# Experts for the two chosen rows of each token, by slots, in place of every expert for every token

### What is the reference?

```python
scores = jax.nn.softmax((xt @ gate_w.T).astype(jnp.float32), axis=-1)
top_vals, top_idx = lax.top_k(scores, TOP_K)                 # TOP_K = 2 of 8
combine = jnp.sum(jax.nn.one_hot(top_idx, N_EXPERTS) * top_vals[..., None], axis=1)

def body(acc, p):
    W1, B1, W2, B2, W3, B3, c = p
    h = jax.nn.silu(xt @ W1 + B1) * (xt @ W3 + B3)
    return (acc + c[:, None] * (h @ W2 + B2), None)
y, _ = lax.scan(body, zeros, (w1, b1, w2, b2, w3, b3, combine.T))
z = (jax.nn.silu(xt @ sw1 + sb1) * (xt @ sw3 + sb3)) @ sw2 + sb2   # shared expert
x = x + y + z
```

### What does the change do?

The host's arrays and all other stages stay. The eight routed experts no longer see all tokens. The routing counts, with a triangular matmul, which place each of the 1024 choices has among those of its expert. Each expert has one tile of 128 slots, and seven more tiles go to the experts that need them, whose numbers are read at run time by the loading queue. An array of slots in HBM is filled with zeros, and GpSimd scatters the normed rows to it with eight indirect DMAs. There are 19 units of 128 rows: four of the shared expert (all tokens, while the routing is under way) and 15 tiles of slots. A unit is computed rows by columns: `up` gives 128 rows by 512 hidden columns for w1 and for w3, `turn_hidden` transposes them, `down` gives 128 rows by 512 columns. Biases come in as one more matmul of a product. Every one of the 15 tiles has its own set of three matrices, loaded and split again where an expert has more than one tile: 16 sets with the shared one. All low parts are made by VectorE. Results go to a second array in HBM; at the end eight indirect DMAs gather them, and VectorE adds the two of each token times their weights.

```diff
--- before.py
+++ after.py
-def experts(nc, stage, norm, x, xT_hi, xT_lo, ident, before, gate, w1, w3, w2, b1, b3, b2):
+def experts(nc, stage, norm, x, xn, xT_hi, xT_lo, ident, before, gate, w1, w3, w2, b1, b3, b2):
     NR = NE - 1
+    MORE = 7
+    SHARED = NT
+    UNITS = SHARED + NR + MORE
+    SETS = 1 + NR + MORE
...
-        raw = [m.sb(f"raw{i}", [P, KT, D]) for i in range(3)]
-        w_hi = [m.sb(f"w_hi{i}", [P, KT, D], F32R) for i in range(3)]
-        w_lo = [m.sb(f"w_lo{i}", [P, KT, D], F32R) for i in range(3)]
-        b1_sb, b3_sb, b2_sb = m.sb("b1", [P, NE, KT]), m.sb("b3", [P, NE, KT]), m.sb("b2", [NE, D])
+        to_slots = nc.dram_tensor(f"{stage}_to_slots", ((NR + MORE) * P, D), F32).ap()
+        of_slots = nc.dram_tensor(f"{stage}_of_slots", ((NR + MORE) * P, D), F32).ap()
+        RAW, XS = 4, 2
+        raw = [m.sb(f"raw{i}", [P, KT, D]) for i in range(RAW)]
+        w_hi = [m.sb(f"w_hi{i}", [P, 2, KT, D], F32R) for i in range(3)]
+        w_lo = [m.sb(f"w_lo{i}", [P, 2, KT, D], F32R) for i in range(3)]
+        bias = m.sb("bias", [S, 3, D], F32R)
+        picks = m.sb("picks", [S, SETS, P], F32R)
+        pick = m.sb("pick", [S, SETS])
...
+        def set_of(u):
+            return max(0, u - SHARED + 1)
+        mats = [(0, 0), (0, 1), (0, 2)]
+        for u in range(2, UNITS):
+            mats += [(u - 1, i) for i in (0, 1) if u - 1 < SETS] + [(u - 2, 2)] * (0 < u - 2 < SETS)
+        nth = {mat: n for n, mat in enumerate(mats)}
...
+        def load(sp, n):
+            w, i = mats[n]
+            if n >= RAW:
+                sp.wait_ge(w_ready, n - RAW + 1)
+            if w == 0:
+                e = NR
+            elif w <= NR:
+                e = w - 1
+            else:
+                if i == 0:
+                    sp.wait_ge(owner_ready, 1)
+                e = sp.value_load(owner_i[0:1, w - NR - 1:w - NR], min_val=0, max_val=NR - 1)
+            sp.dma_start(raw[n % RAW][:, :, :], weights[i][e]).then_inc(w_loaded[n % RAW], 16)
+        def high(act, w, i):
+            n = nth[w, i]
+            act.wait_ge(w_loaded[n % RAW], 16 * (n // RAW + 1))
+            if w >= 2:
+                act.wait_ge((up1_done, up3_done, down_done)[i], SHARED + w - 2)
+            act.activation(w_hi[i][:, w % 2, :, :], raw[n % RAW][:, :, :], ACT.Copy).then_inc(w_hi_ready, 1)
+        def low(dve, w, i):
+            n = nth[w, i]
+            dve.wait_ge(w_hi_ready, n + 1)
+            dve.tensor_tensor(w_lo[i][:, w % 2, :, :], raw[n % RAW][:, :, :], as_f32(w_hi[i][:, w % 2, :, :]),
+                              ALU.subtract).then_inc(w_ready, 1)
...
+            load(sp, 3)
+            sp.wait_ge(constant, 1)
+            every = to_slots.rearrange("(j p) d -> p j d", p=P)
+            sp.dma_start(every, zeros.unsqueeze(1).to_broadcast([P, NR + MORE, D])).then_inc(zeroed, 16)
+            for n in range(RAW, len(mats)):
+                load(sp, n)
...
+            def gate_up(u):
+                act.wait_ge(up1_done, u + 1)
+                act.wait_ge(h_ready, u)
+                act.activation(gated[:, :], ps_u[:, 0, :], ACT.Silu).then_inc(gated_ready, 1)
+            def slots_high(u):
+                act.wait_ge(x_turned, u - SHARED + 1)
+                act.activation(sT_hi[:, :, :], ps_x[:, :].rearrange("p (k c) -> p k c", c=P), ACT.Copy).then_inc(sT_hi_ready, 1)
+            def hidden_high(u):
+                act.wait_ge(h_turned, u + 1)
+                act.activation(hT_hi[:, :, :], ps_h[:, :].rearrange("p (k c) -> p k c", c=P), ACT.Copy).then_inc(hT_hi_ready, 1)
+            def outputs(u):
+                n = u - SHARED
+                act.wait_ge(down_done, u + 1)
+                if n == 0:
+                    act.wait_ge(zeroed, 16)
+                if n >= 2:
+                    act.wait_ge(y_stored[n % 2], 16 * (n // 2))
+                act.activation(ys[:, n % 2, :], ps_y[:, u % 2, :], ACT.Copy).then_inc(y_ready, 1)
...
+            for u in range(UNITS):
+                gate_up(u)
+                if 1 <= u - 1 < SETS:
+                    high(act, u - 1, 0)
+                if SHARED <= u + 1 < UNITS:
+                    slots_high(u + 1)
+                hidden_high(u)
+                if 1 <= u - 1 < SETS:
+                    high(act, u - 1, 1)
+                if u - 1 >= SHARED:
+                    outputs(u - 1)
+                if 1 <= u - 2 < SETS:
+                    high(act, u - 2, 2)
...
-            low(pool, 0, 1)
-            with pool.Fori(0, NE - 1) as e:
-                low(pool, e, 2)
-                low(pool, e + 1, 0)
-            low(pool, NE - 1, 2)
+            def load_rows(u):
+                n = u - SHARED
+                if n >= XS:
+                    pool.wait_ge(x_turned, n - XS + 1)
+                pool.dma_start(xs[:, n % XS, :], to_slots[n * P:n * P + P, :]).then_inc(xs_loaded[n % XS], 16)
+            def store_rows(u):
+                n = u - SHARED
+                pool.wait_ge(y_ready, n + 1)
+                pool.dma_start(of_slots[n * P:n * P + P, :], ys[:, n % 2, :]).then_inc(y_stored[n % 2], 16)
+            pool.wait_ge(pick_ready, 1)
+            for w in range(SETS):
+                if w == NR + 1:
+                    pool.wait_ge(pick_ready, 2)
+                pool.tensor_copy(picks[:, w, :], pick[:, w:w + 1].to_broadcast([S, P])).then_inc(picks_ready, 1)
+                if w == NR:
+                    pool.wait_ge(slots_ready, 1)
+                    pool.wait_ge(zeroed, 16)
+                    for t in range(NT):
+                        for c in range(2):
+                            pool.indirect_dma_start(to_slots[:, :], bass.IndirectOffsetOnAxis(slot_i[:, c, t:t + 1], 0),
+                                                    xn[:, t, :], None).then_inc(scattered, 16)
+            pool.wait_ge(scattered, 16 * 2 * NT)
+            for u in range(SHARED, SHARED + XS):
+                load_rows(u)
+            for u in range(SHARED, UNITS):
+                if u + XS < UNITS:
+                    load_rows(u + XS)
+                store_rows(u)
+            for s in range(2):
+                pool.wait_ge(y_stored[s], 16 * ((NR + MORE + 1 - s) // 2))
+            pool.wait_ge(w_ready, len(mats))
+            for t in range(NT):
+                for c in range(2):
+                    pool.indirect_dma_start(raw[c][:, t, :], None, of_slots[:, :],
+                                            bass.IndirectOffsetOnAxis(slot_i[:, c, t:t + 1], 0)).then_inc(gathered[t], 16)
...
+            def hidden(u):
+                dve.wait_ge(gated_ready, u + 1)
+                dve.wait_ge(up3_done, u + 1)
+                dve.tensor_tensor(h[:, :], ps_u[:, 1, :], gated[:, :], ALU.mult).then_inc(h_ready, 1)
+            def slots_low(u):
+                dve.wait_ge(sT_hi_ready, u - SHARED + 1)
+                dve.tensor_tensor(sT_lo[:, :, :], ps_x[:, :].rearrange("p (k c) -> p k c", c=P), as_f32(sT_hi[:, :, :]),
+                                  ALU.subtract).then_inc(sT_ready, 1)
+            def hidden_low(u):
+                dve.wait_ge(hT_hi_ready, u + 1)
+                dve.tensor_tensor(hT_lo[:, :, :], ps_h[:, :].rearrange("p (k c) -> p k c", c=P), as_f32(hT_hi[:, :, :]),
+                                  ALU.subtract).then_inc(hT_ready, 1)
+            def add_shared(u):
+                dve.wait_ge(down_done, u + 1)
+                dve.tensor_tensor(x[:, u, :], x[:, u, :], ps_y[:, u % 2, :], ALU.add).then_inc(x_shared, 1)
...
+            choose()
+            choose_two()
+            low(dve, 0, 2)
+            for u in range(UNITS):
+                hidden(u)
+                if u == 1:
+                    give_slots()
+                if SHARED <= u + 1 < UNITS:
+                    slots_low(u + 1)
+                if 1 <= u - 1 < SETS:
+                    low(dve, u - 1, 0)
+                hidden_low(u)
+                if 1 <= u - 1 < SETS:
+                    low(dve, u - 1, 1)
+                if 1 <= u <= SHARED:
+                    add_shared(u - 1)
+                if 1 <= u - 2 < SETS:
+                    low(dve, u - 2, 2)
+            dve.wait_ge(x_shared, NT)
             for t in range(NT):
...
+                dve.wait_ge(gathered[t], 32)
+                dve.scalar_tensor_tensor(out=x[:, t, :], in0=raw[0][:, t, :], scalar=part[:, 0, t:t + 1], in1=x[:, t, :],
+                                         op0=ALU.mult, op1=ALU.add).then_inc(x_first, 1)
+                dve.wait_ge(x_first, t + 1)
+                dve.scalar_tensor_tensor(out=x[:, t, :], in0=raw[1][:, t, :], scalar=part[:, 1, t:t + 1], in1=x[:, t, :],
+                                         op0=ALU.mult, op1=ALU.add).then_inc(x_ready, 1)
...
+            def biased(ps, w, i, first):
+                if first:
+                    pe.wait_ge(bias_ready, i + 1)
+                    pe.wait_ge(picks_ready, w + 1)
+                return pe.matmul(ps, picks[:, w, :], bias[:, i, :], start=False, stop=True)
```

(203 more changed lines are left out.)

124 lines of the change are left out of this document (72 added, 52 removed).

### What did one profiled run look like?

The page is one execution under the profiler, slowest core; times in us unless marked ns, Lnnn a source line. Parts: engine busy times, 40 slices in busy tenths (PEclk is TensorE's granted clock), DMA queues, the critical chain, the costliest instruction groups (busy, mean ns, idle before and its releaser), DMA issues. The chain is left out here.

```text
span 1880.5 us, 32055 instructions
## 1 busy us (share of the span) xinstructions
PE 1713.0 (91%) x13456; PEld 1339.0 (71%) x13456; DVE 924.2 (49%) x1601; ACT 626.7 (33%) x950; POOL 295.8 (16%) x125
## 2 busy tenths in 40 slices
PE   6997789999985999999999999999977999995877
PEld 3446668888765787878888787878765777773555
DVE  3225563343433554546464655545544845524655
ACT  2224343332323253334344343525243312221232
POOL 0004022231202000000000000000001523323741
PEclk9998989999997999999999999999987999996788
DMA  9943033132115021211212130303003222215400
GB/s 351 370 154 101 18 124 131 67 112 89 67 49 146 1 71 37 69 39 54 54 36 71 28 80 18 89 1 96 16 2 108 95 85 74 68 35 158 145 16 23
DMA packets 82710, 157.40 MB, mean 84 GB/s; under 512 B 10113, under 2 KB 45569, under 8 KB 76946
## 3 DMA queue, kind: packets, MB, share of 16 engines
q1 hardware_dynamic: 82578, 155.49, 26.1%
HBM read 154.43 MB, written 1.05 MB: 83 GB/s over the span
## 5 line engine op out<-in xcount | busy, mean ns | idle before, releaser
L1546 PE MATMUL cross_ps_r<-cross_T_hi,kv_wk_hi 128*128 128x400 f32 (+1 forms) x512 | 185.3, 362 | 14.7 <-ACT cross_keys L1357 7.8
L1440 DVE CUSTOM_DVE_ANT_0 cross_pr<-cross_ps_s,cross_mask 128x400 f32<-128x400 f32 (+2 forms) x256 | 134.8, 571 | 92.3 <-PE cross_ps_s L1566 91.9
L1546 PE MATMUL cross_ps_r<-cross_T_lo,kv_wk_hi 128*128 128x400 f32 (+1 forms) x512 | 178.3, 348 | 0.0
L1546 PE MATMUL cross_ps_r<-cross_T_hi,kv_wk_lo 128*128 128x400 f32 (+1 forms) x512 | 178.0, 348 | 0.0
L1555 PE MATMUL cross_ps_r<-kv_wv_hi,cross_T_hi 128*128 128x512 f32 (+1 forms) x416 | 170.0, 409 | 0.0
L1555 PE MATMUL cross_ps_r<-kv_wv_hi,cross_T_lo 128*128 128x512 f32 (+1 forms) x416 | 163.9, 394 | 0.0
L1555 PE MATMUL cross_ps_r<-kv_wv_lo,cross_T_hi 128*128 128x512 f32 (+1 forms) x416 | 163.9, 394 | 0.0
L1357 ACT ACTIVATE cross_keys<-cross_ps_r,cross_bk 128x400 f32<-128x400 f32 (+1 forms) x128 | 76.0, 595 | 246.3 <-PE cross_ps_r L1546 246.3
L1376 ACT ACTIVATE cross_pT<-cross_ps_r 128x512 f32<-128x512 f32 (+1 forms) x192 | 92.3, 514 | 159.3 <-PE cross_ps_r L1578 158.6
L1430 DVE TENSOR_TENSOR cross_vals<-cross_ps_r,cross_bv 128x512 f32<-128x512 f32 (+1 forms) x104 | 71.6, 689 | 144.0 <-PE cross_ps_r L1555 141.4
L1578 PE MATMUL cross_ps_r<-all_ident,cross_pr 128*128 128x128 f32 (+1 forms) x832 | 120.2, 283 | 14.6 <-DVE cross_pr L1456 9.2
(11 more groups left out here) (257 smaller groups left out, 3321.7 us busy)
## 6 DMA issues: line engine op xcount, KB each, us to landing
moe_raw<-in_w SPq DMA_DIRECT2D x27, 1024.0 KB, 5.0
ctx_raw_T<-in_ctxT SPq DMA_DIRECT2D x24, 1024.0 KB, 14.2
kv_raw_T<-in_ctxT SPq DMA_DIRECT2D x48, 400.0 KB
ctx_rows_first<-in_ctxN SPq DMA_DIRECT2D x8, 1024.0 KB, 9.8
att_raw_v<-in_a_wv SPq DMA_DIRECT2D x8, 1024.0 KB, 6.3
att_raw_o<-in_a_wo SPq DMA_DIRECT2D x16, 512.0 KB, 4.3
kv_raw_T<-in_ctxT SPq DMA_DIRECT2D x16, 402.0 KB
cross_mask<-in_mask SPq DMA_DIRECT2D x16, 400.2 KB, 4.8
```

The costliest lines, as they stand in the source:

```text
L1440: dve.tensor_tensor_reduce(pr[:, h, cols], ps_s[:, h, 0:CHV[c]], neg[:, cols], 1.0, LOW, ALU.add, ALU.max, cmax[:, h, c:c + 1]).then_inc(m ...
L1546: mm = pe.matmul(ps_r[:, at, 0:CHW[c]], w, t, start=(k == 0 and n == 0), stop=(k == KT - 1 and n == 2))
```

### What were the times without the change?

| what | value |
|---|---|
| time, median of 3 (lowest to highest) | 1886.22 us (1885.13 to 1886.64) |
| the profiled execution, its time | 1882.27 us |
| its span | 1880.5 us |
| granted TensorE clock, mean | 0.949 |
| TensorE busy | 1713.0 us (91%) |
| VectorE / ScalarE / GpSimd busy | 49% / 33% / 16% |
| highest DMA rate in a slice of 47 us | 370 GB/s |
| DMA moved | 157.40 MB |

### What was predicted before the run?

The prediction took TensorE to bound the expert stage. With 15 slot tiles at 10.8 us, the stage would end near 486 us instead of 556, 70 us less, a few given back for the clock: 1820 us, range 1792 to 1852.

### Did it help?

Run time went down by 2.4%.

| what | before | after |
|---|---|---|
| time, median of 4 | 1886.25 us | 1839.73 us (1834.86 to 1842.62) |
| ratio | | 0.9758 (95% interval 0.9743 to 0.9772) |
| the profiled execution, its time | 1882.27 us | 1842.62 us |
| its span | 1880.5 us | 1840.9 us |
| granted TensorE clock, mean | 0.949 | 0.936 |

The kernel is 46.5 us faster. The stage lost 44.9 us.

The account below looks back on a forecast made before the run.

Parts of the forecast that it names:

- Nine experts of 144 matmuls are 292 us of the 310 us: Expert stage before: TensorE matmuls starting every 0.22 us fill 292 of 310 us between routing (246) and last addition (556).
- 10.8 us for each of the 15 slot tiles, 162 us: Slot tiles: TensorE needs about 10 us a unit, VectorE 9, ScalarE 8.3, transfers 9.9; 10.8 us taken, 162 us.
- The first slot tile's up-projection near 301 us: Ahead of the tiles: choice and slot numbers, eight scatters, a reload and shared units put its start near 301 us.
- Last down-projection 5 us, then about 15 us for store and gathers, then additions: Behind the tiles: 5 us, then store and eight gathers with nothing to hide under, about 15 us guessed, then last additions.
- VectorE makes a low part in 2.29 us once GpSimd is idle: Weight splitting in a unit: three low parts on VectorE at 2.29 us each with GpSimd idle, 4.7 us otherwise.
- The strongest way to lose: GpSimd takes 5 us or more per indirect DMA and contention stretches units over 15 us; kernel near 1925 us; slower 0.05.
- given back 4 us for the clock: Off the stage's 70 us saving, a few us were given back for a lower granted clock where TensorE waits.
- the 556 us from which it counted: End of the expert stage before, at its last addition; the forecast put the new end near 486 us, 70 us less.

### Why was the prediction right in direction and 20 us too low?

The forecast was 1820 us, 66 us faster, in a range of 1792 to 1852 us. Measured was 1839.73 us, 46.5 us faster.

**The main cause.** The expert stage was bound by TensorE before (148.72 us busy of 150), its tiles are still bound by TensorE now (129.73 of 140), and the change takes its 512-column matmuls from 1296 to 741. At the 0.227 us between two matmuls in the trace of before, 555 of them are about 126 us. That tiles are what the stage pays for is shown by the run that computed 8 tiles of slots instead of 15: it took 1751.76 us, 88 us less, 12.6 us for each tile. The stage itself went from 325.5 to 280.6 us, so 45 of the 126 us arrived. In this stage TensorE was busy 312.7 us before and 227.2 us after. So it lost 85.4 us of busy time and not 126, and it idles 40.5 us more (53.4 against 12.9 us): about half of the missing 81 us is new work or slower work on TensorE, and half is waiting. The runs and the trace say what most of it is:

- TensorE's own price of a unit, about 40 us. The forecast gave a tile 39 matmuls at 0.22 us and eight transposes at 0.15 us, about 10 us. TensorE needs 11.0 us: in the run with the rows asked for early, and in that with 14 of 16 sets of weights neither loaded nor split, the tiles followed one another in 11.02 us with TensorE busy 110.00 of 110 us. The two groups of four transposes take 0.42 us each, less than the forecast's 1.2 us together. What it left out is that a product of 13 matmuls takes 3.38 us and not 13 times 0.227, 2.95 us: most matmuls start 0.23 us apart, but the start of the one that adds the bias comes 0.32 us after the one ahead of it, the next product's first 0.43 us after that, and its second another 0.34 us later. Over the 8.8 us of 39 matmuls at 0.227 us a tile costs 2.2 us more; times 19 units this is 42 us, somewhat too much, as the four shared units turn no rows.
- Waits for rows, 15 us. This step was missing. GpSimd asked for a later tile's rows behind the store of an earlier tile's output, and waited about 10 us for that output with the row buffer free. With that order changed alone the kernel took 1824.93 us and its stage was 14.6 us shorter. Of these, 10.4 us are TensorE's idle time in the tiles. Part of the rest is its clock: after each of the two long waits, of some 3 us, six to eight matmuls started 0.43 us apart instead of 0.23 us (from 390.3 and 428.6 us).
- The exchange, 17 us. The run without scatters and gathers took 1823.84 us and its stage was 16.9 us shorter: 21.6 us at the two ends, less 4.6 us by which its tiles happened to be slower. The forecast had its larger part, the store and the gathers, about right.
- The choice of experts, about 6 us. It was read from the trace, not isolated by a run: TensorE waits 6.15 us for VectorE's hidden rows, which stand behind the choice in its order (258 to 265 us).

Together 78 us of 81, an account worked out from separate runs and a trace; that it closes so well is partly luck, since the effects need not add and are not all sharply bounded.

**The terms of the forecast one by one.**

- "Nine experts of 144 matmuls are 292 us of the 310 us": right; TensorE was the bound, and the direction follows from it. The sum was made with 0.225 us a matmul, which the forecast wrote as 0.22; the trace has 0.227.
- 10.8 us for each of the 15 slot tiles, 162 us: mis-sized, and this is the step that failed most. Measured were 12.0 us, 180 us in all (310.8 to 490.5 us). The 0.8 us added to TensorE's estimate was meant for VectorE, ScalarE and the DMA coming close to it. They were close, but in the pace of the tiles they cost nothing: with TensorE fully busy the DMA carried 331 GB/s and VectorE worked 88 of 110 us. The extra lay in TensorE itself (11.0 us) and in the order of requests (1.0 us).
- The first slot tile's up-projection near 301 us: it came at 310.8 us. 4.4 us of it lie ahead of the stage. The rest, 5.4 us, is the row reload behind the scatter: the last scatter leaves GpSimd at 295.4 us, the scatters have landed at 302.1 us, and the rows of the first tile at 305.2 us. With the rows asked for early, the wait for the scatters' landing was 5.3 us, and 0.3 us when 14 of the 16 sets of weights were also neither loaded nor split. So most of this is the price of preparing weights beside the scatters.
- Last down-projection 5 us, then about 15 us for store and gathers, then additions, some 23 us in all: 24.7 us (490.5 to 515.2 us). The guess held; eight gathers occupy GpSimd from 500.5 to 511.0 us.
- VectorE makes a low part in 2.29 us once GpSimd is idle: right, 2.27 to 2.33 us in all 48, where it had been 4.7 us beside GpSimd's. The Trainium skill, in "GPSIMD Engine Reference", Specifications, has GpSimd share its SBUF interfaces with VectorE, with contention where a VectorE instruction has two SBUF inputs; the traces of before and after agree with it. At 4.7 us each, three low parts and three passes of 0.7 us would have been 16 us a tile on VectorE, more than TensorE's 11.0 us; this is an estimate from those rows, and no run shows it.
- The strongest way to lose, 5 us or more for each indirect DMA and units of over 15 us, did not come: an indirect DMA of 128 rows mostly took GpSimd about 0.97 us, 2.91 us at most, and 0.30 us passed to the next.

The sum: 4.4 us ahead of the stage, 5.4 before the first tile, 18 in the tiles and 1.7 behind them are the 29 us by which the stage ended later (515.2 us) than forecast (486 us). The kernel's time is off by 20 us only. The forecast had given back 4 us for the clock, which takes 4 of the 29 away. Two more parts are chance: the 556 us from which it counted were read in an execution 4 us faster than the median of before, and the profiled execution after is 3 us slower than its own median. Behind the stage 1.4 us were added. So part of the nearness of 1820 to 1839.73 us is luck.

Of the row transfers, the Trainium skill, in "DMA: Bandwidth & Descriptors", Anatomy of one DMA, gives a DMA issued from GpSimd about 2.0 us plus its bytes over 436 GB/s; for a tile's 256 KB that is an estimate of 2.6 us. The trace agrees for the stores (median 2.5 us) and has 3.2 us for the loads. Even the slowest load, 6.1 us, and 6.9 us in the run that asked earlier, is well below the 11 us of a tile, and so a transfer asked for one tile earlier was hidden whole.

### What carries over to other kernels?

When work on the bound engine is cut, first price what the new layout adds to that same engine for each piece (transposes, bias products, switches), and take it from the spacing of instructions in the trace: here it was a fifth of a tile. Then follow each engine's queue in order: a load that stands behind a store inherits the wait for that store's data, however free its buffer is; here asking one tile earlier brought 15 us. Last, look at engines and transfers beside the bound engine in two places. Where work follows in a steady pace they cost nothing here: with VectorE busy 80% and 331 GB/s moving, a tile took the same 11.02 us as with most of that left out. Where a transfer stands bare, the same work cost 5 us. So no margin belongs on the pace, but one on the ends.

### What did the runs show of the hardware?

- Indirect DMAs of 128 rows of 2 KB, scatter and gather alike, hold GpSimd 0.97 us each in the usual case and follow one another in 1.27 us; single ones took 1.9 and 2.9 us. Eight scatters were landed 19.8 us after the first was issued (282.3 to 302.1 us); with 14 of the 16 sets of weights neither loaded nor split they were landed within 15.0 us (279.5 to 294.5 us, where GpSimd came to wait for them). Eight gathers needed 10.5 us of GpSimd.
- In the run with the rows asked for early the core carried 331 GB/s for 110 us without holding up TensorE, with a granted clock of 1.00.
- The granted clock fell to 0.72 and 0.77 in the 20 us in and after the hole under the choice. In the last down-projection, after TensorE had idled for want of the hidden rows, most matmuls started 0.43 us apart instead of 0.23 us, the lower of the clock's two levels, 1.2 instead of 2.4 GHz (granted 0.68 in the stretch 485 to 516 us). The same spacing followed the two long waits for rows inside the tiles (granted 0.79 from 390 to 398 us).
